# Channel attention, router and scatter as a per-batch pipeline inside the token attention loop

**Trace summary.** One profiled execution on the slowest core, in us unless ns is written; L12 is line 12 of the kernel. 1 busy time (PEld: TensorE's weight loads), 2 busy tenths in 40 slices (PEclk: granted clock), 3 DMA queues, 4 the chain that ended last, 5 costly groups with the idle time before them and its releaser, 6 DMA issues.

```text
span 249.0 us, 5261 instructions
## 1 busy us (share of the span) xinstructions
PE 174.2 (70%) x1583; PEld 125.7 (50%) x1584; DVE 141.1 (57%) x534; ACT 131.0 (53%) x228; POOL 92.3 (37%) x168
## 2 busy tenths in 40 slices
PE   0170278999889698986967985972000899999991
PEld 0040133444344344433866974872000899999980
DVE  3686728456391825294494287846700377777771
ACT  2021439998899769995516232520220267677650
POOL 7127707153451507200330304017871044454443
PEclk9999999999999979997995999555555599999998
DMA  2515180946729292970000000002852433333100
GB/s 64 167 27 129 41 190 3 252 76 181 170 87 205 61 232 53 236 237 1 0 1 3 0 0 3 0 0 106 226 137 65 106 108 95 86 94 94 41 19 0
DMA packets 49462, 22.39 MB, mean 90 GB/s; under 512 B 36236, under 2 KB 47503, under 8 KB 49440
## 3 DMA queue, kind: packets, MB, share of 16 engines
q1 hardware_dynamic: 47360, 18.42, 32.2%
q0 software_dynamic: 1504, 3.17, 4.1%
q10 hardware_dynamic: 576, 0.53, 0.9%
HBM read 9.36 MB, written 4.81 MB: 57 GB/s over the span
## 4 chain that ended last, share of the span: by engine, by line
PE 38%; DVE 21%; DMA 14%; POOL 11%; SPq 6%; issue 6%; ACT 2%; POOLq 0%; DVEq 0%; ACTq 0%
PE psum L1368 9%; PE psum L1377 9%; DMA arena<-stackB 9%; POOL slots L523 6%; PE psum L1164 5%; POOL stackA L435 4%; SPq L351 3%; DMA xin<-in_x 3%; PE psum L1249 2%; PE psum L1151 2%; PE psum L1271 1%; DVE bn L748 1%; PE psum L1189 1%; PE psum L1361 1%; DVE bn L868 1%
## 5 line engine op out<-in xcount | busy, mean ns | idle before, releaser
L556 ACT ACTIVATE arena<-psum 128x1024 f32<-128x1024 f32 x64 | 63.4, 1037 | 8.9 <-PE psum L1151 8.5
L1164 PE MATMUL psum<-arena,vaug 128*32 128x256 f32 x512 | 37.0, 409 | 0.5 <-ACT oT L572 0.4
L533 POOL DMA_INDIRECT out<-arena x23 | 22.6, 982 | 34.7 <-DVE arena L1101 34.7
L1151 PE MATMUL psum<-arena 64*128 64x256 bf16 x256 | 24.7, 284 | 10.7 <-DMA arena<-stackB 8.2
L1377 PE MATMUL psum<-w2s,hj 128*128 x184 | 26.3, 287 | 0.4 <-ACT hj L692 0.3
L1368 PE MATMUL psum<-tTj,w1j 128*128 128x128 f32 x184 | 26.2, 289 | 0.0
L1368 PEld LDWEIGHTS psum<-tTj,w1j 128*128 128x128 f32 x184 | 24.1, 204 | 0.3 <-issue 0.2
L1377 PEld LDWEIGHTS psum<-w2s,hj 128*128 128x128 f32 x184 | 23.0, 197 | 1.4 <-issue 0.9
L523 POOL DMA_INDIRECT slots<-rec,pos x16 | 16.7, 1042 | 17.4 <-DVE pos L1021 12.8
L692 ACT ACTIVATE hj<-hpre 128x512 f32<-128x512 f32 x23 | 14.5, 630 | 14.7 <-DVE hpre L1090 14.3
L1151 PEld LDWEIGHTS psum<-arena 64*128 64x128 bf16 x256 | 8.2, 96 | 27.6 <-issue 15.0
(11 more groups left out here) (199 smaller groups left out, 350.7 us busy)
## 6 DMA issues: line engine op xcount, KB each, us to landing
arena<-slots SPq DMA_DIRECT2D x23, 129.0 KB
w1s<-in_w SPq DMA_DIRECT2D x8, 256.0 KB, 3.9
w2s<-in_w SPq DMA_DIRECT2D x8, 256.0 KB, 4.2
xin<-in_x SPq DMA_DIRECT2D x1, 768.0 KB, 7.9
slots<-padrec SPq DMA_DIRECT2D x5, 129.0 KB, 3.5
slots<-padrec ACTq DMA_DIRECT2D x4, 129.0 KB, 3.8
b2b<-in_b SPq DMA_DIRECT2D x1, 512.0 KB, 5.1
out<-arena POOLq DMA_INDIRECT x23
```

The costliest lines, as they stand in the source:

```text
L533: pool.indirect_dma_start(out_rows, bass.IndirectOffsetOnAxis(ap=recj[:, j, IDENT:].bitcast(I32), axis=0), oj[:, j, :], None, bounds_check ...
L556: act.activation(expo[j % 4][:, :, :, :].rearrange("p t e n -> p t (e n)"), lg_view(j % 2), ACT.Exp).then_inc(s("exp_ready"), 1)
L1151: i = pe.matmul(logit_banks[j % 2][e][:, t * N:t * N + N], keysT[p][rows, t, j, :], qrysT[p][rows, :, j, :], start=True, stop=True)
L1164: i = pe.matmul(pv_bank[32 * jj:32 * jj + 32, half * N:half * N + N], vaug[p][:, t, 4 * g + jj, :], expo[(2 * g + jj // 2) % 4][:, jj % 2, ...
```

**Old kernel.**

| what | value |
|---|---|
| time, median of 3 runs | 248.4 us (247.26 to 250.66) |
| profiled execution, time / span | 250.78 us / 249.0 us |
| PE busy | 174.2 us (70%) |
| DVE busy | 141.1 us (57%) |
| ACT busy | 131.0 us (53%) |
| POOL busy | 92.3 us (37%) |
| mean granted TensorE clock | 0.88 |

**Reference program.**

```python
# x: (8, 256, 128), all f32
x0 = layernorm(x)
x1 = x0 + token_diffusion(layernorm(x0, ln1), ...) * gamma1    # 16 heads of 8
x2 = x1 + channel_diffusion(layernorm(x1, ln2), ...) * gamma2  # 8 heads of 16 channels
y = x + x2
out = y + moe(layernorm(y))

def token_diffusion(x, Wqk, Wv, Wo, tau):        # per batch and head
    logits = (2.0 * dot - q2[..., :, None] - q2[..., None, :]) / sqrt(8) * tau   # 256 x 256
    return (softmax(logits) @ v) @ Wo            # heads joined before Wo

def channel_diffusion(x, Wqk, Wv, Wo, tau):      # per batch, over channels
    dot = einsum('bhcn,bhdn->bhcd', qk, qk)      # 16 x 16 in each of 8 heads
    logits = (2.0 * dot - q2[..., :, None] - q2[..., None, :]) / sqrt(256) * tau
    return (softmax(logits) @ v) @ Wo

def moe(t):                                      # 2048 tokens, 8 experts, top 1
    p = softmax(t @ switch_w + switch_b); e = argmax(p)
    return max(p) * (gelu(t @ w1[e] + b1[e]) @ w2[e] + b2[e])
```

**Patch.** The channel stages, later norms, router, ranks and scatter are cut to one batch and put into the token attention loop: in step b, batch b-2 starts its channel attention, b-3 finishes it and is routed, b-4 is ranked, and b-5 is scattered. The loop runs four steps past the last batch (five on POOL). Three PSUM banks (`bank_a`, `bank_b`, `bank_c`) serve both stages. Two bf16 stacks of each kind take the place of one, with the squared sums split along with the rows on DVE (9 columns) and not by separate operations on POOL. The sums of squares of the channel logits come from the diagonal of the Gram matrix. A running `base` takes the expert counts. Norms 2 and 3 move to POOL, with `pow` and one Newton step. Some weights are loaded from ACT's queue, the copy of each expert tile's tokens before its transpose is gone, and the loops over expert tiles are unrolled.

The core of the diff:

```diff
-        pv_bank = banks[4]
-        aux = banks[5:8]
-        auxb = [a.bitcast(BF16) for a in aux]
+        pv_bank, bank_a, bank_b, bank_c = banks[4:8]
...
+        SW = T * H * SLOT // 2
+        arena = sb("arena", [P, 8 * T * N + 2 * PAIRS * N + 4 * SW])
+        cut = itertools.accumulate([8 * T * N, PAIRS * N, PAIRS * N, 2 * SW, 2 * SW], initial=0)
+        expo_all, keys_all, qrys_all, stA_all, stB_all = [arena[:, a:b_] for a, b_ in itertools.pairwise(cut)]
+        keysT, qrysT = [[x.bitcast(BF16).rearrange("p (q t j n) -> p q t j n", q=2, t=T, n=P)[:, q] for q in range(2)]
+                        for x in (keys_all, qrys_all)]
+        stackA, stackB = [[x.bitcast(BF16).rearrange("p (q k c) -> p q k c", q=2, c=SLOT)[:, q] for q in range(2)]
+                          for x in (stA_all, stB_all)]
...
                 sp.wait_ge(s("keys_ready"), n + 1)
-                sp.wait_ge(s("sums_ready"), n * 2 + 1)
                 ge(sp, s("logits_ready"), (n - 1) * 8)
                 sp.dma_start_transpose(keysT[n % 2].rearrange("p t j n -> p (t j) n"),
-                                       stackA[:, :, :].rearrange("p h c -> p (h c)"))\
+                                       stackA[n % 2].rearrange("p h c -> p (h c)"))\
                     .then_inc(s(f"keysT_{n % 2}"), 16)
...
-                ge(sp, s("tj_copied"), j - RING + 1)
-                sp.dma_start(at_j(recj, j), slots[bass.ds(row, P), :]).then_inc(s(f"rec_loaded{k}"), 16)
+                ge(sp, s("tj_ready"), j - RING + 1)
+                sp.dma_start(recj[:, j, :], slots[bass.ds(row, P), :]).then_inc(s(f"rec_loaded{j % RING}"), 16)
...
+            def inverse_root(v, y, r, m, done=None):
+
+                link(pool.tensor_tensor(y, v, m, ALU.pow))
+                mul(r, y, y)
+                mul(r, r, v)
+                link(pool.tensor_scalar(r, r, -0.5, 1.5, ALU.mult, ALU.add))
+                i = pool.tensor_tensor(y, y, r, ALU.mult)
...
+            def norm2(c):
+                pool.wait_ge(s("stats2_ready"), T * c + T)
+                ge(pool, s("x2T_ready"), c - 1)
+                scale_of(0, mvB, slice(T * c, T * c + T))
+                for t in range(T):
+                    k = T * c + t
+                    pool.tensor_scalar(tn[c % 2][:, t, :], x1[:, k, :], mvB[:, k, 0:1], rr[:, 0, k:k + 1],
+                                       ALU.subtract, ALU.mult).then_inc(s("xn2_ready"), 1)
...
+            def add_x1(c):
+                pool.tensor_tensor(tiles(xin, c), tiles(x1, c), tiles(xin, c), ALU.add).then_inc(s("scaled_ready"), 1)
...
+            for b in range(B + 5):
+                if batch(b - 2):
+                    norm2(b - 2)
+                if batch(b - 5):
+                    scatter(b - 5)
+                if 1 <= b + 1 < B:
+                    values(b + 1)
+                if batch(b - 2):
+                    add_x1(b - 2)
+                if batch(b - 3):
+                    norm3(b - 3)
+                if b + 2 < B:
                     squares(b + 2)
...
+            for b in range(B + 4):
+                att, m, n, c, c1, c2 = batch(b), batch(b - 1), batch(b + 2), batch(b - 2), batch(b - 3), batch(b - 4)
+                if att:
+                    exps(b, 0)
+                    exps(b, 1)
+                if m:
+                    evac_pv(b - 1)
+                if c2:
+                    exp_r(b - 4)
+                if att:
+                    exps(b, 2)
+                if n:
+                    evac_hT(b + 2)
+                if c:
+                    copy_h2T(b - 2)
+                if att:
+                    exps(b, 3)
+                if c:
+                    copy_qc(b - 2)
+                if n:
+                    evac_qv(b + 2)
+                if att:
+                    exps(b, 4)
+                    exps(b, 5)
+                if c1:
+                    copy_t(b - 3)
+                if att:
+                    exps(b, 6)
+                if c:
+                    exp_c(b - 2)
+                if m:
+                    evac_onT(b - 1)
+                if att:
+                    exps(b, 7)
...
+                ca = link.mark(dve.tensor_tensor(qx[:, :, DH:EXT], c0[:, :].unsqueeze(2), neg, ALU.mult))
+                cb = link.mark(dve.tensor_tensor(pf[:, :, DH:EXT], c0[:, :].unsqueeze(2), neg, ALU.mult))
...
+            def diagonal(c):
+
+                dve.wait_ge(s("dots_ready"), c + 1)
+                dve.tensor_tensor(dg[:, :], bank_a[:, 0:D], half_i[:, :], ALU.mult).then_inc(s("dg_ready"), 1)
+
+            def mask_and_max(c):
+                dve.wait_ge(s("gram_ready"), c + 1)
+                link(dve.scalar_tensor_tensor(lg[:, :], bank_a[:, 0:D], cols[:, 5:6], mask[:, :], ALU.mult, ALU.add))
+                dve.tensor_reduce(nmx[:, c:c + 1], lg[:, :], AX_X, ALU.max, negate=True).then_inc(s("lg_ready"), 1)
+
+            def over_sum(c):
+                dve.wait_ge(s("at_ready"), c + 1)
+                link(dve.reciprocal(rsum[:, c:c + 1], ssum[:, c:c + 1]))
+                dve.tensor_scalar(wsc[c % 2][:, :], wogc[:, :], rsum[:, c:c + 1], None, ALU.mult)\
+                   .then_inc(s("wsc_ready"), 1)
+
+            def copy_wp(c):
+                dve.wait_ge(s("wp_ready"), c + 1)
+                dve.tensor_copy(wp[:, :], bank_a[:, 0:D]).then_inc(s("wp_copied"), 1)
+
+            def copy_wpp(c):
+                dve.wait_ge(s("wpp_ready"), c + 1)
+                dve.tensor_copy(wpp[:, :], bank_b[:, 0:D]).then_inc(s("wpp_copied"), 1)
...
+            def result(c):
+                dve.wait_ge(s("scaled_ready"), c + 1)
+                dve.wait_ge(s("x2_ready"), c + 1)
+                dve.tensor_tensor(tiles(rec, c)[:, :, D:2 * D], bank_b[:, 0:N].rearrange("p (t d) -> p t d", d=D),
+                                  tiles(xin, c), ALU.add).then_inc(s("y_ready"), 1)
+                dve.wait_ge(s("y_ready"), c + 1)
+                stats(rec[:, :, D:2 * D], mv, c * T, c * T + T, "stats3_ready")
...
+            def route(c):
+
+                k = slice(T * c, T * c + T)
+                dve.wait_ge(s("rl_ready"), c + 1)
+                link(dve.tensor_tensor(rl[:, k, :], bank_c[:, 32:32 + T * E].rearrange("p (t e) -> p t e", e=E),
+                                       over_t(swb), ALU.add))
+                link(dve.tensor_reduce(rmx[:, k], rl[:, k, :], AX_X, ALU.max))
+                dve.tensor_tensor(rl[:, k, :], rl[:, k, :], over_e(rmx[:, k]), ALU.subtract)\
+                   .then_inc(s("rmx_ready"), 1)
+                dve.wait_ge(s("rmx_ready"), c + 1)
+                link(dve.scalar_tensor_tensor(cand[:, :, :], rl[:, k, :], 0.0, over_t(minus8), ALU.is_ge, ALU.mult))
+                link(dve.tensor_reduce(first[:, :], cand[:, :, :], AX_X, ALU.min))
+                dve.tensor_tensor(oh[:, k, :], over_e(first[:, :]), over_t(minus8), ALU.is_equal)\
+                   .then_inc(s("oh_ready"), 1)
...
+            def place(c):
+
+                k = slice(T * c, T * c + T)
+                dve.wait_ge(s("rank_ready"), c + 1)
+                link(dve.tensor_tensor(rank[:, :, :], bank_c[:, 0:T * E].rearrange("p (t e) -> p t e", e=E),
+                                       over_t(base), ALU.add))
+                dve.tensor_tensor(base[:, :], bank_c[:, 16:16 + E], base[:, :], ALU.add).then_inc(s("placed"), 1)
+                link(dve.tensor_tensor(rank[:, :, :], rank[:, :, :], oh[:, k, :], ALU.mult))
+                link(dve.reduce_sum(first[:, :], rank[:, :, :], AX_X))
+                dve.tensor_copy(pos[:, k], first[:, :]).then_inc(s("pos_ready"), 1)
...
+            dve.wait_ge(s("rest_scaled"), 1)
+            for b in range(B + 4):
+                m, n, c, c1, c2 = batch(b - 1), batch(b + 2), batch(b - 2), batch(b - 3), batch(b - 4)
+                if n:
+                    normalise(b + 2)
+                if b == 1:
+                    dve.wait_ge(s("chan_weights"), 16 * 9)
+                    dve.tensor_scalar(cols[:, 5:6], cols[:, 4:5], 2.0 / N ** 0.5, None, ALU.mult)
+                    dve.tensor_tensor(wogc[:, :], wogc[:, :], g2b[:, :], ALU.mult)
+                    dve.wait_ge(s("consts_ready"), 10)
+                    link(dve.tensor_scalar(minus8[:, :], iota8[:, :], float(E), None, ALU.subtract))
+                if c1:
+                    copy_wp(b - 3)
+                    copy_wpp(b - 3)
+                if c2:
+                    probability(b - 4)
+                if c1:
+                    result(b - 3)
+                if c:
+                    diagonal(b - 2)
+                if m:
+                    divide(b - 1)
+                if n:
+                    b2_ = key_pieces(b + 2)
+                if c:
+                    mask_and_max(b - 2)
+                if n:
+                    query_pieces(b + 2, b2_)
+                if c:
+                    over_sum(b - 2)
+                if m:
+                    residual1(b - 1)
+                if c1:
+                    route(b - 3)
```

(155 more changed lines are left out.)

1040 lines of the change are left out of this document (304 added, 736 removed).

**Predicted.** The prediction took the attention loop as bound by PE and ACT together, then a chain of small waits, with experts PE bound. It summed 248.4 + 24 - 31 - 8 - 4 to 229 us, range 219 to 239 in 8 of 10 cases.

**Outcome.** New time over old: 1.109, so slower.

The changed kernel takes 276.45 us (274.51 to 278.62, four runs) where the kernel before took 249.53 us (247.26 to 251.17, four runs): a ratio of 1.109, with a 95% interval of 1.096 to 1.122. The profiled execution took 278.62 us with a span of 276.9 us, so it is the longest of the four; spans of other kernels are set against it with up to 4 us of scatter in mind (the four spans are 272.8 to 276.9 us).

The account below looks back on a forecast made before the run.

Parts of the forecast that it names:

- +24: Attention loop: grows by about 24 us as six batches' channel and routing work enters it.
- -31: Last batch's first residual to first expert tile: 71.5 us becomes about 40, 31 less.
- -8 at the start: Kernel start: doubled stacks and a chain without POOL sums let the first logits start about 8 us earlier.
- -4 in the experts: Expert stage: dropping the copy of tokens before each expert transpose gives 1 to 4 us; 4 in the sum.
- The total of the tail: Behind the loop, last residual to first expert tile: about 40 us, keeping one batch's chain.
- the chain from the last residual to the last batch's positions: Tail, first part: one batch's chain from residual to its positions, an estimated 24 us.
- the scatters and pad writes: Tail, second part: two scatters and the pad writes, about 9 us.
- the loads: Tail, last part: loads and the first transpose before the first expert tile, 7 us.
- PE's added work at the full clock: Loop: about 32 more PE instructions for a batch, 3.6 us of PE.
- the way named as the strongest to a slower kernel: Shared banks and in-order waits serialise steps to 18 or 19 us, tail 10 us longer: about 257 us; slower 0.03.
- a loop step of about 10.2 us becomes 14 to 15 us: Attention loop: five steps take 14 to 15 us and one 12, from added work and stalls between DVE, POOL and PE.
- The first logits start about 8 us earlier: Kernel start: first logits about 8 us before 33.4 us, as second batch's pieces no longer wait for the first transposes.

Follow-up runs that it names:

- two of PE's waits moved: Kernel with three edits on waits, plus attention-output product issued behind the last value matmuls, ranks and placing in the next step: 257.35 us, ratio 1.028.
- three edits on waits: Changed kernel without square roots of norms 2 and 3, channel stage one step later, attention output ahead of channel softmax: 261.18 us over four executions, ratio 1.036.

**Why the prediction was wrong.**

**The main cause.** The attention loop paid far more for the stages put into it than the tail gave back. A step is the time from one batch's first residual to the next one's. Seven steps, from the first batch's residual to the last's, went from 70.9 to 124.1 us (+53.2), and the stretch from there to the first expert tile fell from 71.5 to 44.2 us (-27.3). The prediction had about +24 and -31, another -8 at the start and -4 in the experts, and so 229 us; 276.45 us were measured, against 249.53. Of the 53.2 us, PE was busy for 36.4 (62.8 us before, 99.2 after) and idle for 16.8 (8.1 and 24.9). The single largest item was the square roots of two norms in POOL's fixed order: with them left out the kernel took 260.26 us. The added busy time is the added work and a lower clock: its granted mean over the steps, from one row of busy time and clock for each, was 0.95 before and 0.84 after.

**What was right.** The total of the tail: 44 us, where about 40 was forecast. Its parts were not: the chain from the last residual to the last batch's positions took 30.2 us where 24 was estimated, the scatters and pad writes 10.0 where 9, the loads 4.0 where 7. PE's added work at the full clock was near enough: with two of PE's waits moved and three edits on waits, a step with all stages but the ranks ran at the full clock and kept PE busy 13.5 us, against 9.24 us in a step before, so about 4.3 us more where 3.6 was estimated. And the way named as the strongest to a slower kernel, shared banks and fixed orders that serialise the steps to 18 or 19 us, came in its size, at 257 us by that estimate and a chance of 0.03. Its steps were sized right (17.2 to 19.7 us in the middle of the loop), its total too low, since it kept the gains elsewhere. That waits in fixed orders have a part is shown; what the three shared PSUM banks add was not tested by any run.

**The step that failed: "a loop step of about 10.2 us becomes 14 to 15 us".** It added PE's work and a little for stalls, and had no term for the clock. The step from 71.7 to 91.4 us took 19.7: PE was busy 16.34 us and idle 3.4. Of the busy time some 13.5 us is its work at the full clock (the step of 13.5 us above), so by this estimate 2.8 us came from the low clock: the granted clock was 0.83 of full over this step, that is stretches at 1.2 GHz between those at 2.4. One trace, of the changed kernel, shows the price. From 93 to 95 us PE was busy only 0.79 us of 2, and at about 97 us the clock fell:

```profile
core 0: us, PE busy (x), PEclk, DMA share, GB/s
93.00:95.00 2.00, 0.79 (x16) 1.00 1.23 223
95.00:97.00 2.00, 1.54 (x11) 0.98 0.88 212
97.00:98.50 1.50, 1.50 (x13) 0.50 0.44 130
98.50:100.40 1.90, 1.90 (x19) 0.52 0.00 0
100.40:102.00 1.60, 1.60 (x12) 1.00 0.00 0
```

The 16 value matmuls at 98.5 us took 1.93 us, and the same 16 took 1.07 us at 104 us in the same step. The Trainium skill, page "TensorE: Matmul & The Clock Gate", section "Part 1: The HAM clock gate (the "warmup" mystery)", says that the clock is set by how busy PE has recently been; the trace agrees as far as PE idles before the drop. The stretch behind the loop had a mean granted clock of 0.68 before, where PE waited often: a hint that waits put into the loop might bring the clock down there too.

**POOL was the largest single item.** The prediction put no term for the norms that the change moves to POOL. Norms 2 and 3 are each a run of linked operations in POOL's fixed order: in the trace after, `pow` on two columns took 0.72 us, the other linked ones 0.2 each, and each normalisation of a 128x128 tile 0.80 us, where DVE took 0.34 for it before. The Trainium skill, page "GPSIMD Engine Reference", section "Engine selection", has one-input element-wise work at about line rate on this engine; the measurement differs, at 2.3 times DVE's duration. With the square roots of norms 2 and 3 left out and all else kept, the kernel took 260.26 us, 16 us less. In the profiled executions 14.0 us of that came from the seven steps, and PE, with the same list of work, was busy 7.3 us less in them: the waits for POOL cost about as much again through the clock. In the last two steps (15.8 and 15.5 us) the chain runs through POOL from the residual to the third norm: norm 2, two scatters, an addition, norm 3. Without the roots the last of them took 10.7 us; the other took 16.0, at a granted clock of 0.89 where it had been 1.00.

**No other single wait or piece of work mattered alone.** Starting the channel stage one step later gave 2.5 us, putting the attention output ahead of the channel softmax 3.1, leaving out a third of the added PE work 3.1, each with an interval that overlaps the changed kernel's. The two edits on waits gave nothing on top of the roots (259.0 us with all three). But leaving out the PE work in addition to the three gave 251.29 us in one run, 7 to 11 us less. A step has several paths of nearly equal length, through PE's own list and through the other engines back to it, and shortening one leaves the next. Even so cut, the kernel was no faster than the one before.

**The start.** "The first logits start about 8 us earlier" did not come, and the term rests on a misread row: 33.4 us is the start of the first batch's fourth group of logits; the first ran at 26.5 us before and at 29.6 after, 3.1 us later. The first batch's pieces began 2.5 us later on DVE (18.4 against 15.9 us), behind norm scales that now take a `pow` of 1.76 us for 8 columns on POOL, and the transposes of its queries landed 5.0 us after their issue where they had taken 3.9; why is open. The doubled stacks did remove the wait of the second batch's pieces for the first transposes (3.7 us before). But PE's fixed order has the third batch's transposes behind three groups of logits, and these waited for the first norm's scales, with a `pow` of 4.26 us for 24 columns on POOL, until 33.4 us (32.7 before). So the first residual was added at 53.8 us, against 51.9. With the `pow` of these norms left out the first logits started at 28.1 us, 1.5 earlier, and the first residual came 3.7 us earlier; the rest of the 8 us was never there.

**The experts.** The stage took 54.8 us after and 54.7 before. PE was busy for 48.5 and 48.8 us of it, and taking the copy from DVE (30.6 us busy, 33.9 before) bought nothing.

**Open.** Which gap makes the clock fall. In the kernel with two of PE's waits moved it fell after a stretch of 2 us with PE busy for 0.63, and stayed up through three such stretches with 0.97 to 1.31. The part of the low clock in the total was not isolated either: that kernel kept the clock up for two steps in which it had stood at 0.90 and 0.81 without the two moves, and was 2.6 us faster, with overlapping intervals. What the shared PSUM banks cost was not tested.

**What to carry to other kernels.**

A software pipeline over in-order engines is to be sized by its round: follow one batch's result from engine to engine back to the place where the next step needs it, in each engine's program order, and count that beside the busy times; here busy times gave 14 to 15 us, and with waits and the clock after them 15.5 to 19.7 were measured. No run here tests whether such a count would have given the right number. A tail that is a chain of waits may be cheap to keep, if the loop that would take its work is already at 90% of two engines: added waits there stop the loop's own work, and TensorE's granted clock can fall with them, as from 0.95 to 0.84 here. An engine with idle time is no place for a chain of small linked operations when their result is needed within the step.

**What the runs showed of the hardware that was not expected.**

`pow` on POOL is slow by the column: 0.72 us for 2, 1.75 for 8 and 4.25 for 24 (128 partitions, f32), about 0.16 us for each further column, where a multiplication of the same shapes took 0.2 us. These groups of the changed kernel up to 60 us, by shape, show two of them and a multiplication (line engine op, shapes, busy us, mean ns, idle before):

```profile
L353 POOL TENSOR_TENSOR rr<-ve,mhalf 128x24 f32<-128x24 f32 x1 | 4.2, 4247 | 0.1
L380 POOL TENSOR_TENSOR vaug<-vs,ones 128x128 f32<-128x128 f32 x8 | 3.0, 398 | 4.6 <-PE psum L944 4.6
...
L353 POOL TENSOR_TENSOR rr<-ve,mhalf 128x8 f32<-128x8 f32 x1 | 1.7, 1749 | 0.1
```

So a `pow` takes longer than a whole 128x128 multiply of two inputs on POOL (0.40 us).

And nearly the same PE work, 138 to 144 instructions in a step without ranks, kept PE busy 13.49 and 13.67 us at a granted clock of 1.00, 14.94 at 0.90 and 16.23 at 0.81, in two kernels that differ only in where two of PE's waits stand.
